# One gathered tile in sixteen quads fetched row by row by SyncE, in four stages of a graph network kernel

### What is the reference?

```python
h = jnp.maximum(_layernorm(x), 0.0)
x = x + segment_sum(h[src], dst) / max(count, 1) @ W_l.T + b_l + h @ W_r.T       # first layer
x = x + concat([h, segment_sum(w[:, b:b+1] * h[src], dst) for b in 2]) @ W ...   # second, w = coeff[etypes]
x = x + attention over the edges of each src: q[src], (k + We edge_attr)[dst], v[dst]  # third
x = x + segment_sum(h[dst], src)                                                 # last sum
```

### Which lines change?

A new class `Fetcher` is added. It has two buffers of rows ([128, width]), two lists of 128 row numbers in one partition, and semaphores for each. With EVERY = 16 and LOADS = 8 its `step`, called once a quad by the engine that owns it, loads eight row numbers of the present list into registers and issues eight DMAs of one row each, from the table to one partition of the buffer. So a list of 128 rows takes 16 quads. At its first step it waits for the list and, from the third list on, until the tile two before is used, and issues the load of the next list. List n goes to the fourth tile of quad begin + 16 (n + 1) + 1 (`quad_of`), two quads behind its last rows.

GpSimd issues three gathers instead of four in such a quad. TensorE's wait on the gathers becomes a running count; for a fetched quad it waits also for 128 x 16 counts of the fetcher, and takes the fourth tile's matmul operand from the fetcher's buffer.

- First layer: SyncE, begin 6, 24 lists. The lists are written once at the start: SyncE loads block and place of the 24 tiles (`far_words`), VectorE makes row numbers of them (`far_index`) between its own first ones and `deal.lay`, SyncE stores them as `listed_dst` in HBM and waits for that at q = 6.
- Second layer: SyncE, begin 6, 24 lists, the same `listed_dst`. Its steps stand four at a time behind each pair of loads. GpSimd clears the semaphores of the phase between at the end, for they are handed on and used again.
- Attention: SyncE, begin 4, 24 lists, 1 KB rows, in room lent by the accumulator; a step in each quad behind the load of words. Four quads behind the fetched quad's index SyncE waits for its rows and for `msg_ready`, and copies the tile into `kv` by one DMA (`lay_down`); VectorE waits for that one.
- Last sum: SyncE, begin 0, 25 lists; ScalarE another `Fetcher`, begin 8, 24 lists. The lists are read out of the sorted edges, 128 numbers of 4 B.

The diff, cut to its core (the first layer's and the second's TensorE parts are as that of the last sum):

```diff
+class Fetcher:
+    def __init__(self, nc, own, engine, tag, table, width, begin, lists=None, edges=None, room=None):
+        self.nc, self.engine, self.table, self.begin, self.width = nc, engine, table, begin, width
...
+        self.count = (TILES // 4 - 2 - begin) // EVERY
+    def quad_of(self, n):
+        return self.begin + (n + 1) * EVERY + 1
+    def number_at(self, q):
+        n, r = divmod(q - self.begin - 1, EVERY)
+        return n - 1 if r == 0 and 1 <= n <= self.count else None
+    def load_list(self, eng, n):
+        if self.lists is not None:
+            eng.dma_start(self.listed[n % 2], self.lists[n:n + 1, :]).then_inc(self.listed_ready[n % 2], 16)
+            return
+        t = self.quad_of(n) * 4 + 3
+        eng.dma_start(self.listed[n % 2], self.edges[t * P:(t + 1) * P, 0:1].rearrange("r w -> w r"),
+                      allow_slow_non_contiguous=True).then_inc(self.listed_ready[n % 2], 16)
+    def step(self, eng, q, freed):
+        if q < self.begin or q - self.begin >= self.count * EVERY:
+            return
+        n, first = (q - self.begin) // EVERY, (q - self.begin) % EVERY * LOADS
+        if q == self.begin:
+            self.load_list(eng, 0)
+        if first == 0:
+            eng.wait_ge(self.listed_ready[n % 2], 16 * (n // 2 + 1))
+            if n >= 2:
+                eng.wait_ge(*freed(self.quad_of(n - 2)))
+            if n + 1 < self.count:
+                self.load_list(eng, n + 1)
+        _, rows = self.nc.values_load_multi_w_load_instructions(
+            self.listed[n % 2][0:1, first:first + LOADS], engines=(self.engine,), min_val=0, max_val=NB * P - 1,
+            skip_runtime_bounds_check_because="the sort writes row numbers below NB * P")
+        for r in range(LOADS):
+            eng.dma_start(self.rows[n % 2][first + r:first + r + 1, 0:self.table.shape[1]], self.table[bass.ds(rows[r], 1), :]).then_inc(self.rows_ready[n % 2], 16)
+    def wait_rows(self, eng, n):
+        eng.wait_ge(self.rows_ready[n % 2], 16 * P * (n // 2 + 1))
...
+        by_sp = Fetcher(nc, own, ENGINE.SP, f"{tag}_sp", table, D, 0, edges=sorted_edges)
+        by_act = Fetcher(nc, own, ENGINE.Activation, f"{tag}_act", table, D, EVERY // 2, edges=sorted_edges)
+        fetched_at = lambda q: [(f, f.number_at(q)) for f in (by_sp, by_act) if f.number_at(q) is not None]
...
+                for k in range(2):
+                    load_words(k)
+                for q in range(QUADS):
+                    if q % Q16 == 0 and q // Q16 + 2 < TILES // T16:
+                        load_words(q // Q16 + 2)
+                    by_sp.step(sp, q, freed)
+            @block.scalar
+            def _(act):
+                for q in range(QUADS):
+                    by_act.step(act, q, freed)
...
-                    for j in range(H):
+                    for j in range(H - len(fetched_at(q))):
...
-                    pe.wait_ge(rows_ready[b], 16 * H * (q // RING + 1))
+                    gathered[b] += H - len(fetched_at(q))
+                    pe.wait_ge(rows_ready[b], 16 * gathered[b])
+                    of = [rows[b][:, j, :] for j in range(H)]
+                    for fetcher, n in fetched_at(q):
+                        fetcher.wait_rows(pe, n)
...
+                far = 4 * by_sp.quad_of(0) + 3
+                sp.dma_start(far_words[:], sorted_edges.rearrange("(t p) w -> p t w", p=P)[:, far:TILES:4 * EVERY, 0:2]).then_inc(far_loaded, 16)
                 attributes(0)
+                sp.wait_ge(far_indexed, 1)
+                sp.dma_start(listed.rearrange("n p -> p n"), far_index[:].rearrange("p n a -> p (n a)"), allow_slow_non_contiguous=True).then_inc(far_stored, 16)
                 for q in range(QUADS):
+                    if q == FIRST:
+                        sp.wait_ge(far_stored, 16)
+                    by_sp.step(sp, q, freed)
...
+                dve.wait_ge(far_loaded, 16)
+                nc.vector.scalar_tensor_tensor(far_index[:], far_words[:, :, 0:1], float(P), far_words[:, :, 1:2], ALU.mult, ALU.add).then_inc(far_indexed, 1)
...
+                    for q in range((k - WORDS + 1) * Q16, (k - WORDS + 2) * Q16):
+                        by_sp.step(sp, q, freed)
+                for q in range((TILES // T16 - WORDS + 1) * Q16, QUADS):
+                    by_sp.step(sp, q, freed)
...
+                    s, q = half(m)
+                    n = by_sp.number_at(m)
+                    by_sp.wait_rows(sp, n)
+                    sp.wait_ge(msg_ready, m - 3)
+                    sp.dma_start(kv[s][:, q * Q + Q - 1, :], by_sp.rows[n % 2]).then_inc(laid_by, 16)
                 for m in range(HALVES):
                     if m >= AHEAD:
                         sp.wait_ge(scored, m - AHEAD + 1)
                     sp.dma_start(words[m % AHEAD], rows[m]).then_inc(words_ready[m % AHEAD], 16)
+                    lay_down(m - 4)
+                    if m == 4:
+                        sp.wait_ge(guard_ready, 1)
+                    by_sp.step(sp, m, freed)
+                for m in range(HALVES - 4, HALVES):
+                    lay_down(m)
...
-                    dve.wait_ge(kv_ready[n % 4], (i + n // 4) * (16 * Q) + 16 * Q)
+                    dve.wait_ge(kv_ready[n % 4], 16 * gathers_upto(4 * i + n))
+                    if taken(4 * i + n):
+                        dve.wait_ge(*freed(4 * i + n))
```

More of the change, by code:

```diff
@@ L602, in one_hot @@
                                    places.to_broadcast([P, tiles, P]), ALU.is_equal)
+class Fetcher:
+    def __init__(self, nc, own, engine, tag, table, width, begin, lists=None, edges=None, room=None):
+        self.nc, self.engine, self.table, self.begin, self.width = nc, engine, table, begin, width
+        self.lists, self.edges = lists, edges
+        if room is None:
+            self.listed = [own.enter_context(nc.sbuf_tensor(f"{tag}_listed{n}", [1, P], I32))[:] for n in range(2)]
+            self.rows = [own.enter_context(nc.sbuf_tensor(f"{tag}_fetched{n}", [P, width], F32))[:] for n in range(2)]
+        else:
+            self.rows = [room[:, n * width:(n + 1) * width] for n in range(2)]
+            self.listed = [room[0:1, 2 * width + n * P:2 * width + (n + 1) * P].bitcast(I32) for n in range(2)]
+        self.listed_ready, self.rows_ready = ([own.enter_context(nc.semaphore(f"{tag}_{name}_ready{n}")) for n in range(2)] for name in ("listed", "fetched"))
+        self.semaphores = self.listed_ready + self.rows_ready
+        self.count = (TILES // 4 - 2 - begin) // EVERY
[30 more added lines that the diff above has]
+        eng.wait_ge(self.rows_ready[n % 2], 16 * P * (n // 2 + 1))
@@ L632, in _, with load_words @@
                 blocks = tiles_of(sorted_edges, T16)
-                for k in range(TILES // T16):
+                def load_words(k):
                     if k >= 3:
@@ L1100, in sum_deal_phase @@
         pairs_of = lambda q: 2 * (q + 1)
+        freed = lambda q: (summed, pairs_of(q))
+        by_sp = Fetcher(nc, own, ENGINE.SP, "l0_sp", table, cols, FIRST, lists=listed)
+        done_here.extend(by_sp.semaphores)
+        taken = lambda q: 0 if by_sp.number_at(q) is None else 1
+        far_words, far_index = sb("far_words", [P, LISTED, 2], BF16), sb("far_index", [P, LISTED, 1], I32)
+        far_loaded, far_indexed, far_stored = sem("far_loaded"), sem("far_indexed"), sem("far_stored")
         Q16 = T16 // H
@@ L1149, in _ @@
                     pool.nop(nofuse=True)
-                    for j in range(H):
+                    for j in range(H - taken(q)):
                         pool.indirect_dma_start(rows[b][:, j, 0:D], None, table,
@@ L1184, in _ @@
                     nc.vector.memset(rows[b][:, :, D:cols], 1.0)
+                for n in range(2):
+                    nc.vector.memset(by_sp.rows[n][:, D:cols], 1.0)
                 nc.vector.memset(acc[:], 0.0).then_inc(cleared, 1)
@@ L1221, in _ @@
                     pe.wait_ge(oh_ready, q + 1)
-                    pe.wait_ge(rows_ready[b], 16 * H * (q // RING + 1))
+                    gathered[b] += H - taken(q)
+                    pe.wait_ge(rows_ready[b], 16 * gathered[b])
+                    of = [rows[b][:, j, :] for j in range(H)]
+                    if taken(q):
+                        by_sp.wait_rows(pe, by_sp.number_at(q))
+                        of[H - 1] = by_sp.rows[by_sp.number_at(q) % 2]
                     for j in range(H):
@@ L1664, in _ @@
                     pe.wait_ge(scaled, q + 1)
-                    pe.wait_ge(rows_ready[b], 16 * H * (q // RING + 1))
+                    gathered[b] += H - taken(q)
+                    pe.wait_ge(rows_ready[b], 16 * gathered[b])
+                    rows_of = [rows[b][:, j, :] for j in range(H)]
+                    if taken(q):
+                        by_sp.wait_rows(pe, by_sp.number_at(q))
+                        rows_of[H - 1] = by_sp.rows[by_sp.number_at(q) % 2]
                     for j in range(H):
@@ L1897, in attend_phase @@
         HALVES = 2 * GROUPS
```

(6 more changed lines are left out.)

46 lines of the change are left out of this document (34 added, 12 removed).

### Where does the old version spend its time?

The page is one execution under the profiler, slowest core; times in us unless marked ns, Lnnn a source line. Parts: engine busy times, 40 slices in busy tenths (PEclk is TensorE's granted clock), DMA queues, the critical chain, the costliest instruction groups (busy, mean ns, idle before and its releaser), DMA issues. The chain is left out here.

```text
span 9654.6 us, 111112 instructions
## 1 busy us (share of the span) xinstructions
PE 5769.7 (60%) x28659; PEld 4406.5 (46%) x28659; DVE 6268.9 (65%) x14884; ACT 2670.2 (28%) x8519; POOL 6762.4 (70%) x7106
## 2 busy tenths in 40 slices
PE   5466787778784466655666566666666244444443
PEld 2144565555554344444445455555555233333333
DVE  8999788888884566666666566666666533333333
ACT  0044111111111344444443255555555100000000
POOL 0077777777776677777776677777777577777776
PEclk6555999999997677777777899999999555555555
DMA  1000333333336433333333344444444222222224
GB/s 32 14 14 14 82 92 93 92 92 92 92 90 140 85 55 55 55 55 55 55 55 36 108 111 112 111 112 112 111 111 108 49 54 54 54 54 54 54 54 60
DMA packets 1411288, 707.04 MB, mean 73 GB/s; under 512 B 1167308, under 2 KB 1271608, under 8 KB 1410536
## 3 DMA queue, kind: packets, MB, share of 16 engines
q0 software_dynamic: 254160, 559.07, 23.1%
q1 hardware_dynamic: 1156504, 140.86, 10.4%
HBM read 595.05 MB, written 104.05 MB: 72 GB/s over the span
## 5 line engine op out<-in xcount | busy, mean ns | idle before, releaser
L1534 POOL DMA_INDIRECT l_rows<-h_tab,l_index x1616 | 1530.7, 947 | 507.5 <-issue 455.3
L650 POOL DMA_INDIRECT l_rows<-h_tab,l_words x1616 | 1524.7, 943 | 515.7 <-issue 407.5
L1151 POOL DMA_INDIRECT l_rows<-h_tab,l_index x1616 | 1526.4, 945 | 506.6 <-issue 467.2
L693 PE MATMUL l_sums<-l_onehot,l_rows 128*128 128x128 f32 x3232 | 826.9, 437 | 1294.0 <-issue 1127.6
L1669 PE MATMUL l_sums<-l_weighted,l_rows 128*128 128x256 f32 x3232 | 1186.8, 531 | 647.5 <-issue 530.8
L693 PEld LDWEIGHTS l_sums<-l_onehot,l_rows 128*128 128x128 f32 x3232 | 719.7, 328 | 1401.2 <-issue 1300.4
L681 DVE TENSOR_TENSOR acc<-acc,l_sums 128x128 f32 x1616 | 463.8, 287 | 1324.0 <-PE l_sums L693 1118.6
L1548 ACT ACTIVATE l_weighted<-l_onehot,l_weights 128x128 f32<-128x128 bf16 x3232 | 987.5, 388 | 1109.6 <-DVE l_onehot L601 1045.3
L1669 PEld LDWEIGHTS l_sums<-l_weighted,l_rows 128*128 128x128 f32 x3232 | 816.7, 265 | 816.3 <-issue 551.5
L1596 DVE TENSOR_TENSOR acc<-acc,l_sums 128x256 f32 x1616 | 678.3, 420 | 677.0 <-PE l_sums L1669 523.0
L1938 POOL DMA_INDIRECT l_kv<-kv_tab,l_words x816 | 796.8, 977 | 248.6 <-issue 248.6
(11 more groups left out here) (374 smaller groups left out, 10371.5 us busy)
## 6 DMA issues: line engine op xcount, KB each, us to landing
staged<-tmp SPq DMA_DIRECT2D x195, 304.0 KB, 2.6
l_rows<-h_tab,l_index POOLq DMA_INDIRECT x3232
l_rows<-h_tab,l_words POOLq DMA_INDIRECT x1616, 2.5
by_src<-words_src SPq DMA_DIRECT2D x96, 152.0 KB, 3.3
l_kv<-kv_tab,l_words POOLq DMA_INDIRECT x816, 2.8
l_attr<-in_edge_attr SPq DMA_DIRECT2D x44, 272.0 KB, 5.0
l_kv<-kv_tab,moments POOLq DMA_INDIRECT x600
h_tab<-h SPq DMA_DIRECT2D x21, 448.0 KB, 3.0
```

The costliest lines, as they stand in the source:

```text
L650: pool.indirect_dma_start(rows[b][:, j, :], None, table, bass.IndirectOffsetOnAxis(ap=words[k % 3][:, at + j, 0:1], axis=0)).then_inc(rows ...
L693: done = nc.tensor.matmul(sums[q % SUMS][:, j, 0:P], rows[b][:, j, :], onehot[b][:, j, :], start=True, stop=True)
L1151: pool.indirect_dma_start(rows[b][:, j, 0:D], None, table, bass.IndirectOffsetOnAxis(ap=index[q // Q16 % WORDS][:, q % Q16 * H + j, :], ax ...
L1534: pool.indirect_dma_start(rows[b][:, j, :], None, h_tab, bass.IndirectOffsetOnAxis(ap=index[q // Q16 % WORDS][:, q % Q16 * H + j, :], axis ...
```

### How fast was the old version?

| | us |
|---|---|
| median of 3 runs | 9674.96 (9657.1 to 9678.51) |
| span of the profiled execution | 9654.6 |
| busy: PE, PEld, DVE | 5769.7, 4406.5, 6268.9 |
| busy: ACT, POOL | 2670.2, 6762.4 |
| DMA: software queue (POOL), share of 16 engines | 23.1% |
| DMA: hardware queue (SP), share of 16 engines | 10.4% |

### What happened to the run time?

The kernel now needs 1.6% less time.

| | before | after |
|---|---|---|
| median of four runs, us | 9674.79 | 9521.58 |
| span of the profiled execution, us | 9654.6 | 9501.8 |
| gathers of GpSimd in the four stages | 6464 | 6343 |
| row transfers of SyncE and ScalarE | 0 | 12416 and 3072 |

The ratio of after to before is 0.984, with a 95% interval of 0.9826 to 0.9854: 153 us less. The forecast was 9530. The forecast time and its sign held. Two of the prices behind it, that of a row and that of a load of row numbers, did not, and the experiments show how near the kernel stands to the rival in which it is slower.

A forecast was written before the change was run, and what follows sets the result against it. GpSimd's gathers were taken to bound all four stages: 9654.6 - 151.9 for gathers left out + 7 lost in the first layer = 9509.7 us profiled, plus 20.4 for the median, 9530 us; range 9505 to 10050 us.

The forecast's parts named there:

- GpSimd bounds all four stages: In the four gathering stages GpSimd's gathers, about 1.25 us each, set the pace; leaving some out saves 151.9 us.
- The consumers' slack: In the four stages the consumers have 0.9, 1.3, 2.8 and at least 0.7 us to spare per quad.
- The row, 0.475 us: On SyncE's queue each fetched row costs 0.475 us, address arithmetic hidden; bounds 0.41 to 0.64 us.
- The load, 0.60 us: On SyncE, loading eight row numbers into registers costs 0.60 us, taken from VectorE's load of eight numbers.
- The step: On SyncE, eight rows and their load of row numbers take 4.40 us a quad.
- SyncE's windows: SyncE's work per 16 quads: 72.5 us (last sum), 79.0 (first layer), 77.3 (second), 77.9 (attention), against 77.4, 78.7, 78.9, 80.6.
- the 7 us taken off for the first layer: In the first layer SyncE slightly exceeds its window, losing 24 x 0.3 = 7 us of the gain.
- A: SyncE becomes the bound mildly, with rows at 0.525 us overrunning the layers' and attention's windows: 9926 us; chance 0.16.
- D: In the last sum SyncE and ScalarE hold each other up when issuing rows: 9880 to 10310 us; chance 0.11.
- B: A SyncE row costs 0.48 to 0.495 us; first layer no gain or small loss: 9550 to 9640 us; chance 0.12.
- C: A SyncE row costs 0.64 us like the single-partition transfers, slowing all four stages: 11350 us; chance 0.08.
- E: TensorE's or VectorE's own loop takes over once GpSimd is faster; no size given, left out of the chances.

The follow-up runs named there:

- run 9: Changed kernel with ScalarE also fetching 12 tiles a layer, four rows a quad: in both layers 9484.5 us, in the second layer only 9497.44 us.
- run 8: Kernel before with the change in the last sum alone, eight rows a quad, lists placed 8 bytes further in their partition: 9873.34 us, ratio 1.0221.
- run 3: Kernel before with the change in the last sum alone (SyncE and ScalarE, 49 tiles): 9594.84 us, ratio 0.994.
- run 2: Changed kernel with the 121 gathers left out but nothing fetched, a neighbouring tile's rows used in the sums: 9500.59 us, ratio 0.9842.
- runs 3 to 8: Kernel before with the change in the last sum alone, in variants of fetching engine, rows per group and list place: 9592.83 to 10061.13 us.
- run 1: Changed kernel with all fetches kept, but GpSimd gathers all four tiles again and fetched tiles go unused: 9656.79 us, ratio 1.0004.
- runs 5 and 8: Kernel before with the change in the last sum alone: with ten rows a quad 10061.13 us; with lists 8 bytes further 9873.34 us.
- run 4: Kernel before with the change in the last sum alone, SyncE's fetcher only (25 tiles), ScalarE issuing nothing: 9629.12 us, ratio 0.9968.

### Why was the prediction right, and where it wasn't?

**GpSimd bounds all four stages.** Right: leaving out 121 gathers gave 152.1 us against 151.9 worked out. One reading on the way was wrong: in the earlier trace rows TensorE too is busier than GpSimd in the first layer (396 us against 378), not VectorE alone. It did not matter, for the gain came there as in the other stages.

**The consumers' slack.** Right: TensorE's idle time before the last sum's matmuls went from 1128 to 1039 us, and it never became the bound.

**The row, 0.475 us.** Too large: 0.412 at the median and 0.425 on average, at the lowest of its bounds (0.41 to 0.64). The term was mis-sized by its neighbours. The weight loads go over 128 partitions and last 0.43 us in this queue, a row's transfer 0.228. The rows of starts, which gave the upper bound, are 3.1 KB each, four packets of 782 B in the packet records; a fetched row is one of 512 B there, beside a packet of 4 B. The argument that address arithmetic hides in the wait for the transfer before was wrong too: its 37 ns and the move's 29 stand openly between the transfers.

**The load, 0.60 us.** Too small: 0.79 us on SyncE, 1.93 with the list 8 bytes further. The prediction took VectorE's load for SyncE's. The trace of before had more to say on it:

```profile
L147 DVEq TENSOR_LOAD <-blk_dst x808: 338/343/597, 998.0 to 5231.8; - x162
L147 DVEq TENSOR_LOAD <-ends_src x7: 313/598/599, 5242.4 to 5252.6; - x7
```

The first line's loads are of four numbers, the second's of eight but for one of a single number (0.31 us), so the price grows with the count. The floor of some 600 ns that the Trainium skill gives for a tensor load ("DMA: Bandwidth & Descriptors", Latency and other measured facts) agrees with the eight and not with the four; ScalarE's loads of four in run 9 take 0.49 us. The measurements decide: 600 ns is no floor here.

**The step.** The two errors partly cancel: 4.19 us against 4.40. That the forecast came so near is luck in one respect. Had the lists stood 8 bytes further, the same forecast would have missed by 271 us in the last sum alone (run 8 against run 3), and no row of before that was read showed that.

**SyncE's windows.** With the measured step, 67.0 us plus what SyncE had before is 69.1, 75.6, 73.9 and 74.5 us by the prediction's own terms (last sum, first layer, second, attention), against 77.4, 78.7, 78.9 and 80.6 allowed: it fits in all four, tightest in the first layer, as foreseen. SyncE's waits in the trace bear it out, with 6.9, 3.9, 5.3 and 7.0 us a window. (In the last sum the list's own load was put at 0.47 us and lasts 1.1.) So the 7 us taken off for the first layer were no loss of SyncE's. The first layer did give 26.2 and not 30.0 us, but it gave no more in run 2, where nothing was fetched (1991.9 us from first to last start, with the fetches 1991.4), and where its code is that of before it took 2018.4 to 2021.5 us in runs 3 to 8 and 2017.6 in the one trace it is compared with. The missing 3.8 us are not a price of the fetches; most of them lie within that spread, and no run shows a cause for the rest.

**What the row transfers cost GpSimd.** Nothing that can be told: run 1 is within 0.1%, and a fetched tile arrives in time. (The landing time of a load of words, 3.6 us, for which the prediction points to rows 1, is this line of the DMA issues of the kernel before:)

```profile
l_words<-dealt_dst SPq DMA_DIRECT2D x202, 16.0 KB, 3.6
```

**The rivals.** A did not come about, but runs 5 and 8 make it happen with ten rows or a shifted list, at the price its rate gives. D is refuted by run 4: of the rule of the Trainium skill that two sequencers share and lock the descriptor block ("Perfetto Trace Analysis", DMA Instruction — HWDGE) SyncE shows no effect here, with a transfer of 0.228 us every 0.41 with ScalarE beside it or without. B and C fell with the row's price, E with run 2.

### What carries over to other kernels?

Where one engine's issue of gathers bounds a stage, idle queues of other engines can take a share of them row by row, and the gain here was that of the gathers left out, as long as the helpers' step stays shorter than the bound engine's. Work that out as a rate per window with everything the helper issues already, and keep some tenths of a us in hand: beyond the point the loss grows by the full excess in every window. A price taken from another engine or another shape is a guess even when it looks flat over a few sizes.

### What did the runs show of the hardware?

- SyncE issued a row transfer (one partition, 512 B or 1 KB, address from a register) each 0.412 us at the median, of which 0.228 is the transfer's record; transfers over 128 partitions showed 0.35 to 0.43. ScalarE's rows were 0.370 us apart, with a record of 0.213.
- SyncE's rows were as far apart with ScalarE's beside them as without (0.411 us, runs 3 and 4).
- Loads of row numbers into SyncE's registers from a list in SBUF, at multiples of 16 bytes into the list: eight 0.79 us, ten 1.21, sixteen 1.25, twenty 1.47. Starting 8 bytes off such a place, eight took 1.93 and ten 2.34 us. On ScalarE four took 0.49 and eight 0.83, on VectorE four 0.34 and eight 0.60.
- GpSimd's indirect gathers kept their 1.25 us beside 15488 small transfers.
